# Whole-array staging and straight engine programs in a recommendation tower on one core

**Trace summary.** How to read it: one execution, slowest core, us unless ns; L and a number is a source line. 1 busy time by engine, 2 the same in 40 slices (tenths; PEclk the granted TensorE clock), 3 DMA queues, 4 the chain that set the end, 5 groups by cost and what they waited for, 6 DMA issues and landing times.

```text
span 584.2 us, 14828 instructions
## 1 busy us (share of the span) xinstructions
PE 503.8 (86%) x6272; PEld 408.6 (70%) x6272; DVE 216.9 (37%) x373; ACT 116.1 (20%) x193; POOL 414.9 (71%) x438
## 2 busy tenths in 40 slices
PE   0768958989998999979699996999799997979972
PEld 0647847868787877868478775878677785867862
DVE  2756313324343433434144341434334331433421
ACT  2543201212131211211021211212121210311210
POOL 6777777777777777777777777777777777777400
PEclk9889978989999999999799997999999898999977
DMA  6673252242525242432524333242323224252100
GB/s 213 226 228 105 55 54 55 54 57 54 52 54 46 58 50 59 48 58 53 51 54 46 59 51 57 50 55 54 53 52 51 57 49 56 54 46 57 36 2 0
DMA packets 25391, 37.58 MB, mean 64 GB/s; under 512 B 14112, under 2 KB 14368, under 8 KB 25376
## 3 DMA queue, kind: packets, MB, share of 16 engines
q0 software_dynamic: 13824, 28.34, 29.1%
q1 hardware_dynamic: 11552, 9.02, 5.3%
HBM read 37.31 MB, written 0.01 MB: 64 GB/s over the span
## 4 chain that ended last, share of the span: by engine, by line
PE 45%; POOL 31%; issue 12%; DMA 10%; POOLq 0%; DVE 0%; ACT 0%; DVEq 0%; ACTq 0%
POOL rows L260 31%; PE acc L450 10%; PE acc L451 10%; PE acc L454 10%; DMA rows<-table,ids 10%; PE gram L484 6%; PE trans L446 5%; PE second L450 1%; PE second L454 1%; PE second L451 1%; PE misc L521 1%; PE misc L499 1%; DMA ids<-ids 0%; DVE prod L371 0%; POOLq L256 0%
## 5 line engine op out<-in xcount | busy, mean ns | idle before, releaser
L260 POOL DMA_INDIRECT rows<-table,ids x432 | 414.2, 959 | 133.3 <-issue 128.3
L450 PE MATMUL acc<-w_hi,emb_hi 128*128 128x512 f32 x432 | 191.2, 443 | 0.1
L451 PE MATMUL acc<-w_lo,emb_hi 128*128 128x512 f32 x432 | 177.7, 411 | 0.0
L454 PE MATMUL acc<-w_hi,emb_lo 128*128 128x512 f32 x432 | 177.0, 410 | 0.0
L362 DVE TENSOR_TENSOR emb_lo<-trans,emb_hi 128x512 fp32r<-128x512 f32 (+1 forms) x112 | 75.0, 670 | 128.0 <-ACT emb_hi L280 127.0
L446 PE MATMUL trans<-ident,rows 128*128 128x128 f32 x432 | 69.6, 284 | 55.1 <-DMA rows<-table,ids 55.1
L280 ACT CAST emb_hi<-trans 128x512 fp32r<-128x512 f32 (+1 forms) x112 | 64.0, 571 | 211.4 <-PE trans L446 211.2
L446 PEld LDWEIGHTS trans<-ident,rows 128*128 128x128 f32 x432 | 54.5, 146 | 70.4 <-DMA rows<-table,ids 47.6
L454 PEld LDWEIGHTS acc<-w_hi,emb_lo 128*128 128x128 f32 x432 | 85.7, 198 | 21.3
L353 DVE COPY embT<-trans 128x512 f32<-128x512 f32 (+1 forms) x112 | 74.4, 665 | 58.7 <-ACT emb_hi L280 58.7
L451 PEld LDWEIGHTS acc<-w_lo,emb_hi 128*128 128x128 f32 x432 | 86.1, 199 | 13.8
(11 more groups left out here) (32 smaller groups left out, 209.9 us busy)
## 6 DMA issues: line engine op xcount, KB each, us to landing
w_raw<-weights SPq DMA_DIRECT2D x16, 512.0 KB, 4.7
rows<-table,ids POOLq DMA_INDIRECT x432
ids<-ids SPq DMA_DIRECT2D x16, 13.5 KB
extra<-dense SPq DMA_DIRECT2D x16, 8.0 KB
out<-y SPq DMA_DIRECT2D x16, 0.5 KB, 8.7
b_sb<-b SPq DMA_DIRECT2D x1, 128.0 KB
w_sb<-w SPq DMA_DIRECT2D x1, 128.0 KB
```

Source lines behind the costliest of these rows:

```text
L260: nc.gpsimd.indirect_dma_start(rows[:, f, :], None, tables[f], bass.IndirectOffsetOnAxis(ap=ids_sb[tile.parity][:, f:f + 1], axis=0),).the ...
L450: nc.tensor.matmul(into, hi, weight_hi, start=first, stop=False)
L451: nc.tensor.matmul(into, hi, weight_lo, start=False, stop=False)
L454: return nc.tensor.matmul(into, lo, weight_hi, start=False, stop=final)
```

**Timings so far.**

| what | before |
|---|---|
| median of 3 runs (lowest to highest) | 582.15 us (578.58 to 582.67) |
| span of the profiled execution | 584.2 us |
| TensorE matmul busy | 503.8 us, 86% |
| GpSimd busy | 414.9 us, 71% |
| VectorE busy, ScalarE busy | 216.9 us, 116.1 us |
| queue of instruction transfers (q8) | 12 packets, 0.20 MB |
| HBM read, mean rate | 37.31 MB, 64 GB/s |

**Task.**

```python
e = jnp.stack([tbl_0[ids[:, 0]], tbl_1[ids[:, 1]],
...
    tbl_26[ids[:, 26]]], axis=1)
interactions = jnp.einsum('bfd,bgd->bfg', e, e)
flat_interactions = interactions[:, _TRIU_I, _TRIU_J]
z = jnp.concatenate([e.reshape(B, -1), flat_interactions], axis=1)
h = jnp.concatenate([z, dense_ctx], axis=1)      # (2048, 3823)
h = jnp.maximum(h @ W_top1 + b_top1, 0.0)        # 512
h = jnp.maximum(h @ W_top2 + b_top2, 0.0)        # 256
y = h @ W_top3                                   # (2048, 1)
```

**Change tried.** Ids and dense features are rearranged on the host into one row per partition, loaded with one DMA each, and kept for all 16 tiles. The dense features reach `extra`, now a single buffer, by a VectorE copy. Results collect in the columns of one array, are transposed once by TensorE at the end, copied by ScalarE and stored with one DMA as 16 rows of 128. Every engine's program is unrolled over the 16 tiles.

```diff
-def over_tiles(engine, body):
-    body(tile_of(0), None, 0)
-    body(tile_of(1), tile_of(0), 1)
-    with engine.Fori(1, TILES // 2) as i:
-        even = Tile(i * 2, i, 0)
-        odd = Tile(i * 2 + 1, i, 1)
-        body(even, Tile(i * 2 - 1, i - 1, 1), 2)
-        body(odd, even, 3)
+def over_unrolled(engine, body):
+    for t in range(TILES):
+        body(tile_of(t), tile_of(t - 1) if t else None, t)
     body(None, tile_of(TILES - 1), TILES)
...
-        ids_sb = [sb(f"ids{b}", [P, FEATURES], I32) for b in range(2)]
+        ids_sb = sb("ids_sb", [P, TILES * FEATURES], I32)
+        dense_sb = sb("dense_sb", [P, TILES * DENSE])
...
-        extra = [sb(f"extra{b}", [P, EXTRAS]) for b in range(2)]
+        extra = sb("extra", [P, EXTRAS])
...
-        y = [sb(f"y{b}", [P, 1]) for b in range(2)]
+        y = sb("y", [P, TILES])
+        y_rows = sb("y_rows", [TILES, P])
...
+            sp.dma_start(ids_sb[:, :], ids[:, :]).then_inc(ids_loaded, 16)
...
+            sp.dma_start(dense_sb[:, :], dense[:, :]).then_inc(dense_loaded, 16)
+
+            sp.wait_ge(y_rows_ready, 1)
+            sp.dma_start(out[:, :], y_rows[:, :]).then_inc(stored, 16)
+            sp.wait_ge(stored, 16)
...
-                            bass.IndirectOffsetOnAxis(ap=ids_sb[tile.parity][:, f:f + 1], axis=0),
+                            bass.IndirectOffsetOnAxis(
+                                ap=ids_sb[:, tile.t * FEATURES + f:tile.t * FEATURES + f + 1], axis=0),
...
+            act.wait_ge(y_transposed, 1)
+            nc.scalar.copy(y_rows[:, :], misc[0:TILES, :P]).then_inc(y_rows_ready, 1)
...
             def extras(prev, n):
+                if n >= 2:
+                    dve.wait_ge(extra_transposed, prev.t)
+                else:
+                    dve.wait_ge(dense_loaded, 16)
+                nc.vector.tensor_copy(extra[:, DENSE_AT:ONE_AT],
+                                      dense_sb[:, prev.t * DENSE:(prev.t + 1) * DENSE]).then_inc(extra_ready, 1)
                 dve.wait_ge(prod_ready, prev.t + 1)
...
-                if n >= 3:
-
-                    dve.wait_ge(stored[prev.parity], prev.half * 16)
...
-                                               accum_out=y[prev.parity][:, :]).then_inc(y_ready, 1)
+                                               accum_out=y[:, prev.t:prev.t + 1]).then_inc(y_ready, 1)
...
-            over_tiles(pe, step)
+            over_unrolled(pe, step)
+
+            pe.wait_ge(y_ready, TILES)
+            nc.tensor.transpose(misc[0:TILES, :P], y[:, :], ident[:, :]).then_inc(y_transposed, 1)
```

More of the change, by code:

```diff
@@ L78, with __init__ @@
 class Tile:
-    def __init__(self, t, half, parity):
-        self.t, self.half, self.parity = t, half, parity
+    def __init__(self, t, parity):
+        self.t, self.parity = t, parity
     def chunks(self, q):
@@ L93, in tile_of @@
 def tile_of(t):
-    return Tile(t, t // 2, t % 2)
-def over_tiles(engine, body):
-    body(tile_of(0), None, 0)
-    body(tile_of(1), tile_of(0), 1)
-    with engine.Fori(1, TILES // 2) as i:
-        even = Tile(i * 2, i, 0)
-        odd = Tile(i * 2 + 1, i, 1)
-        body(even, Tile(i * 2 - 1, i - 1, 1), 2)
-        body(odd, even, 3)
+    return Tile(t, t % 2)
+def over_unrolled(engine, body):
+    for t in range(TILES):
+        body(tile_of(t), tile_of(t - 1) if t else None, t)
     body(None, tile_of(TILES - 1), TILES)
@@ L163, in build @@
         small_loaded = sem("small_loaded")
-        ids_loaded = [sem(f"ids_loaded{b}") for b in range(2)]
-        dense_loaded = [sem(f"dense_loaded{b}") for b in range(2)]
+        ids_loaded = sem("ids_loaded")
+        dense_loaded = sem("dense_loaded")
         gathered = [sem(f"gathered{q}") for q in range(NQ)]
-        stored = [sem(f"stored{b}") for b in range(2)]
+        stored = sem("stored")
         ident_zero = sem("ident_zero")
@@ L193, in build @@
         y_ready = sem("y_ready")
+        y_transposed = sem("y_transposed")
+        y_rows_ready = sem("y_rows_ready")
         block = ctx.enter_context(nc.Block())
@@ L251, in step @@
                     return
-                pool.wait_ge(ids_loaded[tile.parity], tile.half * 16 + 16)
+                if n == 0:
+                    pool.wait_ge(ids_loaded, 16)
                 for q, features in enumerate(CHUNKS):
@@ L261, in step @@
                             rows[:, f, :], None, tables[f],
-                            bass.IndirectOffsetOnAxis(ap=ids_sb[tile.parity][:, f:f + 1], axis=0),
+                            bass.IndirectOffsetOnAxis(
+                                ap=ids_sb[:, tile.t * FEATURES + f:tile.t * FEATURES + f + 1], axis=0),
                         ).then_inc(gathered[q], 16)
-            over_tiles(pool, step)
+            over_unrolled(pool, step)
         @block.scalar
@@ L285, in compact_products @@
                 if n >= 2:
-                    act.wait_ge(extra_ready, prev.t * 2)
+                    act.wait_ge(extra_ready, prev.t * 3)
                 nc.scalar.copy(prod[:, :].rearrange("p (g f) -> p g f", f=FEATURES),
@@ L325, in step @@
                         split_weights(j)
-            over_tiles(act, step)
+            over_unrolled(act, step)
+            act.wait_ge(y_transposed, 1)
+            nc.scalar.copy(y_rows[:, :], misc[0:TILES, :P]).then_inc(y_rows_ready, 1)
         @block.vector
@@ L332, in _ @@
             nc.vector.memset(gram[:, :, :], 0.0).then_inc(cleared, 1)
[L333 to L337, removed]
+            nc.vector.memset(extra[:, ONE_AT:], 0.0).then_inc(cleared, 1)
+            dve.wait_ge(cleared, 2)
+            nc.vector.memset(extra[:, ONE_AT:ONE_AT + 1], 1.0).then_inc(cleared, 1)
             def split_weights(j):
@@ L374, in extras @@
             def extras(prev, n):
+                if n >= 2:
[4 more added lines that the diff above has]
+                                      dense_sb[:, prev.t * DENSE:(prev.t + 1) * DENSE]).then_inc(extra_ready, 1)
                 dve.wait_ge(prod_ready, prev.t + 1)
-                if n >= 3:
-                    dve.wait_ge(extra_transposed, prev.t - 1)
                 runs = prod[:, 0:RUNS * (FEATURES + 1)].rearrange("p (f k) -> p f k", k=FEATURES + 1)
-                nc.vector.tensor_copy(extra[prev.parity][:, 0:RUNS * DIST].rearrange("p (f k) -> p f k", k=DIST),
+                nc.vector.tensor_copy(extra[:, 0:RUNS * DIST].rearrange("p (f k) -> p f k", k=DIST),
                                       runs[:, :, 1:DIST + 1]).then_inc(extra_ready, 1)
-                nc.vector.tensor_copy(extra[prev.parity][:, RUNS * DIST:PAIRS],
+                nc.vector.tensor_copy(extra[:, RUNS * DIST:PAIRS],
                                       runs[:, 0:HALF, DIST + 1]).then_inc(extra_ready, 1)
@@ L431, in step @@
                         split_weights(j)
-            over_tiles(dve, step)
+            over_unrolled(dve, step)
         @block.tensor
@@ L488, in transpose_extras @@
             def transpose_extras(prev, n):
[L489 to L493, removed]
+                if n == 1:
+                    pe.wait_ge(cleared, 3)
+                pe.wait_ge(extra_ready, prev.t * 3 + 3)
                 if n >= 2:
@@ L498, in transpose_extras @@
                     part = slice(x * P, (x + 1) * P)
-                    last = nc.tensor.transpose(misc[:, part], extra[prev.parity][:, part], ident[:, :])
+                    last = nc.tensor.transpose(misc[:, part], extra[:, part], ident[:, :])
                 last.then_inc(extra_transposed, 1)
@@ L578 @@
     arrays = {
-        "ids": inputs["ids"],
-        "dense": inputs["dense_ctx"],
+        "ids": np.asarray(inputs["ids"]).reshape(TILES, P, FEATURES).transpose(1, 0, 2).reshape(P, -1),
+        "dense": np.asarray(inputs["dense_ctx"]).reshape(TILES, P, DENSE).transpose(1, 0, 2).reshape(P, -1),
         **{f"table{f}": inputs[f"tbl_{f}"] for f in range(FEATURES)},
@@ L591 @@
           for name, a in arrays.items()}
-    out = nc.dram_tensor("out", (BATCH, 1), F32, kind="ExternalOutput").ap()
+    out = nc.dram_tensor("out", (TILES, P), F32, kind="ExternalOutput").ap()
     build(nc, ap["ids"], ap["dense"], [ap[f"table{f}"] for f in range(FEATURES)], ap["weights"],
@@ L595 @@
     r = run_bass_kernel_spmd(nc, [arrays], core_ids=[0])
-    return r.results[0]["out"]
+    return r.results[0]["out"].reshape(BATCH, 1)
```

**Outcome.** The edit saved 1.6% of the run time.

The changed kernel took 573.51 us (median of 4 runs, 571.45 to 574.61); beside it the kernel before took 582.41 us (578.58 to 587.08). The ratio is 0.9844, with a 95% interval of 0.9804 to 0.9885: faster by 1.6%, about 9 us. The profiled execution of the changed kernel took 574.61 us, with a span of 572.7 us.

What follows compares the result with a forecast made beforehand. The prediction took GpSimd's gathers to bound the kernel, with only its two ends moving: -5.5 last landing, +1.1 transpose and copy, +1 ids load, -1.7 gap after the loop, sum -5.1, giving 577 us, range 570 to 586.

Steps and rivals of the forecast that it cites:

- GpSimd's gathers set the pace: Over the run: 432 gathers at 1.27 us each, 34.2 us per tile, last ending near 551 us; rate unchanged.
- The last landing: End of kernel: sixteen rows of 512 bytes land in about 3 us instead of 8.7 us, -5.5 us.
- the new transpose and copy: End of kernel: these steps and their handshakes cost about +1.1 us.
- the larger ids load: Start of kernel: loading sixteen times the bytes of ids costs about +1 us.
- lie off the path: Within the run: taking small transfers, waits and loop jumps off engines other than GpSimd does not change the gather rate.
- the sum: Whole kernel: the forecast changes at its two ends add to -5.1 us, giving 577 us.
- The slack: Across the run: TensorE stays ahead of the gathers, waiting 55.1 us in all for rows, 3.4 us per tile.
- The gap after the loop: Last tile's Gram products: TensorE's 3.32 us idle, taken as code arriving, becomes 1.56 us with straight code, -1.7 us.
- The gaps in the other tiles: Gram products of the other tiles: a 1.56 us gap appears in each and fits into 3.4 us of waiting.
- The rival that was named: TensorE's straight code arrives late: two 3.3 us gaps per tile, 106 us, about 628 us; slower by over 1%: 0.15.

**Why the prediction was right in its size and wrong in a step.**

**The main cause.** The gain of 9 us comes from the result stores: sixteen stores of 128 rows of 4 bytes became one store of 16 rows of 512 bytes. With tile-by-tile stores put back into the changed kernel it took 601.56 us instead of 573.51. With only TensorE's loop put back it took 573.49 us, and with only the tile-by-tile loads put back 573.46 us. So neither straight TensorE code nor whole-array loads brought anything that these runs can show. The straight programs of the other engines were not tried alone, but nothing is left for them: the kernel before, left in its loops and without the stores of tiles 0 to 14, took 576.98 us; a last store as quick as the new one would take some 4.5 us off that (an estimate: 6.87 us from the store's issue to the end there, 1.78 in the changed kernel, and 0.62 for the new steps), which gives 572.5 us.

**Which engine sets the pace.** The prediction held that GpSimd's gathers set the pace and that the change would leave them alone. That was right: 1.27 us per gather in both kernels, and the last one ended 0.5 us later after the change.

**The last landing.** It was forecast at -5.5 us, with +1.1 for the new transpose and copy. From the last store's issue to the end of the span the time fell from 8.07 to 1.78 us, -6.29, and the new steps cost 0.62. The mechanism was right and the size nearly so. The first gather began 0.72 us later, as the larger ids load was forecast to cost about 1.

**The step that failed.** The prediction said that the small transfers taken off the run "lie off the path". The loads do; the stores do not. While one store of 512 bytes was under way, the packets of gathered rows, which share the DMA engines with it, took up to 5.5 us each, and TensorE waited 5.11 us in one piece and then ran 4 us at a granted clock of 0.50. After the earlier hold-ups TensorE caught up, since it waited for rows again; after the last it did not: after a wait of 3.20 us and 4.7 us at a mean clock of 0.66 it came 5.86 us behind the last gather instead of 1.69. That is the -4.2 us that the sum lacked. With the kernel before left in its loops and only the stores of tiles 0 to 14 left out, it took 576.98 us against 583.70, 0.9905 of its time (0.987 to 0.9939): by the medians 6.7 of the 9 us come from stores within the run (3.6 to 7.6 by the interval), though no line of the page shows an engine waiting for one of them.

The slack that the prediction set against such losses, 55.1 us of TensorE's waiting or 3.4 us per tile, hid the hold-ups. Five of the 14 waits, 22.1 us, fall into the first 41 us; each of the other nine, 33.0 us in all, ends 6 to 11 us after the issue of a store. Without those stores TensorE waited as long after the start (32.5 us), but in 46 pieces of at most 1.6 us, so the total alone could not tell the two apart.

**The gap after the loop.** The forecast gave straight code -1.7 us there, and the stretch shrank by 1.70: the number came out right by luck, since the loop was not the reason. The gap is code arriving, as the prediction took it to be: it ended 1.2 us after a code packet. But with the loop kept and the results stored once, it is 2.18 us, as in straight code (2.14), and with the loops kept and the fifteen stores of tiles 0 to 14 left out it is 2.38; with straight code and tile-by-tile stores it is 3.49. So the stores stretched the 3.32 us before. How they did is not shown: the store of tile 14, issued at 549.64, had just landed (8.5 us later) when the code packet of that moment began at 558.17; that packet took 2.84 us, where none took over 1.5 us in the changed kernel or 1.4 us without the fifteen stores. No run took away that one store alone.

**The gaps in the other tiles.** The forecast was that a gap of about 1.56 us in each tile would fit into TensorE's waiting for rows. Beside one store at the end that was right: 23.1 us of gaps in 16 pieces, 41.9 us of waiting left, no change of time (573.51 us straight, 573.49 looped). The rival that was named, straight code arriving so late that the time rises, needed no second gap per tile, only the 4-byte stores. With both together the gaps were 44.5 us and the kernel took 601.56 us; with straight TensorE code as the only change, no run was under 593.38 us, against 583.96 us for the kernel before. Where the 28 us went can be read from the pages of the kernel with both and of the changed kernel: TensorE lost 21.4 us more in gaps of the Gram products and was busy 16.4 us longer (513.7 against 497.3, at a mean granted clock of 0.925 against 0.975), while it waited 16.6 us less for rows (25.3 against 41.9). That is 21.2 us, and the slow last store is most of the rest. How much of the lower clock follows from the gaps was not separated.

So 577 lies 3.5 us above 573.5 mainly because one term was missing (-4.2); the others were each within a microsecond of their pieces, the -1.7 by luck.

**How the code arrives.** TensorE's code came in 12 packets and 0.20 MB while it was looped, and in 49 and 0.80 MB straight, about 16 KB each; the gaps in the 256 small Gram products of a tile came to 6.5 us in all looped and 23.1 us straight, beside one store. In the trace of the changed kernel each of the 16 gaps ends 1.2 to 1.5 us after the end of a code packet; the other 33 packets left no such gap. The Trainium skill, on its page "Runtime: NRT & Kernel Launch" in the section "Instruction fetch mechanics", says that TensorE's instructions pass a FIFO of 128 KiB, refilled in blocks of 16 KiB by a DMA queue of its own, that crossing a block is mostly hidden, and that full unrolling is preferred, since a taken branch can force a fetch. By the block size, the trace agrees (packets of 16,384 bytes); it does not agree that the crossing is hidden in these products (16 gaps of 0.7 to 4.2 us), nor that unrolling pays here (573.51 us against 573.49 looped).

**What to carry to other kernels.**

Results that lie one number to a partition are worth collecting and turning into long rows before they are stored: here the cost of the 4-byte stores was paid by the gathers and the code that were under way beside them, not by the engine that issued them. Look at the busy share of a queue against the bytes that it moves; a queue that is slower for the same packets (here 29.1% against 18.9%) may be held up by another. Before waiting is counted as slack, look at the single waits and at what is under way when they occur. Before a loop is unrolled, look at what its code fetch shares the DMA engines with, and at whether the loop costs anything at all.

**What the hardware showed that was not expected.**

- A store of 128 rows of 4 bytes took 6.5 to 10.5 us to land, even with nothing else left to move (8.07 us to the end of the span); one of 16 rows of 512 bytes took 1.4 us. On the page "DMA: Bandwidth & Descriptors", "Specifications", the Trainium skill says that transfers under 512 bytes are read-modify-writes; the runs agree that such a store is slow, not why; loads of 64- and 108-byte rows in the run cost nothing here (573.46 us), and no run shows at which size a store becomes quick.
- The slow store holds up others without being busy itself: 0.7% for its packets, 64.6% for the gathers' in the same 12 us. Over 2 us per packet took 288 gather packets with sixteen such stores, all started within 9.3 us of a store's issue, and none with one store of long rows. (With only the last 4-byte store there was none either, but that store came 19 us after the last gather.) What the store does to the DMA engines meanwhile, the traces do not show.
- Two changes that each cost or bring under 10 us were far from additive: straight TensorE code made no difference beside one store (573.51 against 573.49 us, within some 2 us), and lost at least 9.4 us beside sixteen small ones.
